# Second sweep of a graph network: residual rows requested one chunk earlier, TensorE's maxima steps moved behind later score groups

**Trace summary.** How to read it: one execution, slowest core, us unless ns; L and a number is a source line. 1 busy time by engine, 2 the same in 40 slices (tenths; PEclk the granted TensorE clock), 3 DMA queues, 4 the chain that set the end, 5 groups by cost and what they waited for, 6 DMA issues and landing times. The chain is left out here.

```text
span 4528.9 us, 75426 instructions
## 1 busy us (share of the span) xinstructions
PE 3448.6 (76%) x19146; PEld 2674.6 (59%) x19147; DVE 1900.2 (42%) x6965; ACT 1604.3 (35%) x3258; POOL 3095.4 (68%) x3340
## 2 busy tenths in 40 slices
PE   1477677777767677675878888888888888888887
PEld 1356555555555555553666666666666666666665
DVE  5333222222222222223555555555555554545544
ACT  5433222222222222223434334334334334343343
POOL 7467777777777777774766666666666666666662
PEclk5566555555555655656999999999999999899998
DMA  5223323333233232333444434444434434444442
GB/s 159 66 75 85 80 76 80 78 77 80 75 80 79 77 80 75 80 79 85 124 112 115 118 115 115 117 115 116 117 113 117 118 110 120 109 116 117 114 115 67
DMA packets 390323, 446.83 MB, mean 99 GB/s; under 512 B 111896, under 2 KB 314862, under 8 KB 390256
## 3 DMA queue, kind: packets, MB, share of 16 engines
q0 software_dynamic: 100352, 205.72, 18.3%
q1 hardware_dynamic: 276940, 233.83, 17.4%
q10 hardware_dynamic: 12964, 6.53, 0.5%
HBM read 387.58 MB, written 58.21 MB: 98 GB/s over the span
## 5 line engine op out<-in xcount | busy, mean ns | idle before, releaser
L513 POOL DMA_INDIRECT attention_t<-source_rows,attention_idx x1552 | 1536.1, 990 | 493.9 <-issue 492.8
L513 POOL DMA_INDIRECT gin_hs<-h_rows,gin_idx x1472 | 1407.0, 956 | 435.8 <-issue 435.8
L678 PE MATMUL gin_sums<-gin_hot,gin_hs 128*128 128x40 f32 x3136 | 684.8, 412 | 0.0
L678 PEld LDWEIGHTS gin_sums<-gin_hot,gin_hs 128*128 128x128 f32 x3136 | 670.3, 329 | 22.4 <-issue 21.7
L1206 ACT ACTIVATE attention_tT<-attention_pre_ps 128x512 f32<-128x512 f32 x392 | 234.0, 597 | 1229.1 <-PE attention_pre_ps L1096 1229.0
L1096 PE MATMUL attention_pre_ps<-attention_evT,attention_w_edge 128*128 128x512 f32 x784 | 466.6, 681 | 2.6 <-DMA attention_evT<-in_edge_attr_cols 2.6
L1119 PE MATMUL attention_sc_q<-attention_qw,attention_tT 128*128 x3136 | 419.0, 278 | 0.0
L1119 PEld LDWEIGHTS attention_sc_q<-attention_qw,attention_tT 128*128 128x128 f32 x3136 | 400.1, 200 | 0.0
L1153 PE MATMUL attention_sum_ps<-attention_e_hot,attention_t 128*128 128x96 f32 x3136 | 389.1, 284 | 0.0
L1153 PEld LDWEIGHTS attention_sum_ps<-attention_e_hot,attention_t 128*128 128x128 f32 x3136 | 373.1, 199 | 12.3 <-issue 0.2
L1351 DVE TENSOR_TENSOR attention_masked<-attention_masked,attention_row_bank 128x80 f32<-128x80 f32 x784 | 126.3, 230 | 596.0 <-PE attention_row_bank L1141 595.7
(11 more groups left out here) (184 smaller groups left out, 5417.9 us busy)
## 6 DMA issues: line engine op xcount, KB each, us to landing
attention_evT<-in_edge_attr_cols SPq DMA_DIRECT2D x196, 512.0 KB
attention_t<-source_rows,attention_idx POOLq DMA_INDIRECT x1552, 2.6
gin_hs<-h_rows,gin_idx POOLq DMA_INDIRECT x1472
attention_qw<-qk_cols SPq DMA_DIRECT2D x98, 160.0 KB
attention_cw<-qk_bias_cols SPq DMA_DIRECT2D x98, 132.0 KB
attention_fade<-fades SPq DMA_DIRECT2D x98, 132.0 KB
gin_x<-in_x SPq DMA_DIRECT2D x98, 128.0 KB
residual_rows<-gin_r SPq DMA_DIRECT2D x98, 128.0 KB, 2.0
```

Source lines behind the costliest of these rows:

```text
L513: gp.indirect_dma_start(out=out[:, k, :], out_offset=None, in_=rows[:, :], compute_op=op, in_offset=bass.IndirectOffsetOnAxis(ap=idx[:, k: ...
L678: mm = pe.matmul(sums[j][:, bass.ds(off, WIN)], hs[bk.k][:, k, :], hot[j][:, k, :], start=False, stop=True, skip_group_check=True)
```

**Starting point.**

| what | value |
|---|---|
| time, median of three | 4536.91 us |
| profiled execution: time, span | 4530.53 us, 4528.9 us |
| busy PE / PEld / DVE | 3448.6 / 2674.6 / 1900.2 us |
| busy ACT / POOL | 1604.3 / 3095.4 us |
| window 2600 to 4400 us: PE / POOL / DVE | 1510.45 / 1180.45 / 934.29 us |
| granted TensorE clock in that window | 0.92 of full speed |

**Task.**

```python
def _L1_gnn_ref(x, edge_index, edge_type, edge_vector, gamma, beta, Wt, bt, Wq, bq, Wk, bk, Wv, bv):
    ...
    x_j = h[src]
    x_i = h[dst]
    t = jax.nn.gelu(jnp.concatenate([x_j, edge_vector], axis=1) @ Wt + bt, approximate=False)
    q = x_i @ Wq + bq
    k = t @ Wk + bk
    attn = jnp.sum(k * q, axis=-1, keepdims=True)
    attn = attn * edge_type / d_sqrt
    m = jax.ops.segment_max(attn, dst, num_segments=N_NODES)
    e = jnp.exp(attn - m[dst])
    s = jax.ops.segment_sum(e, dst, num_segments=N_NODES)
    a = e / (s[dst] + EPS_SM)
    msg = a * (t @ Wv + bv)
    aggr = jax.ops.segment_sum(msg, dst, num_segments=N_NODES)
    return residual + jax.nn.gelu(aggr, approximate=False)
```

**Modification.** On SyncE's queue the store of a chunk moves to the front of the step, ahead of the loads, and the request for residual rows at the end of the step is for the chunk of four steps ago where it was for that of five steps ago. On TensorE the turn of the maxima of the chunk before (`turn_scores`) moves from behind quad 0's row turn to behind quad 0's scores; the turn of the block maxima (`spread_maxima`) and the end products move from behind quad 0's scores to behind quad 1's.

```diff
                     def step(f, mid, late, last, c4, c5, c6):
+                        if c6:
+                            store(c6)
                         if f:
                             loads(f)
                         if last:
                             spread_fade(last)
-                        if c6:
-                            store(c6)
-                        if c5:
-                            own_rows(c5)
+                        if c4:
+                            own_rows(c4)
                     over_stages(sp, step, 7, 2 * PEEL)
...
                             load_offsets(pe, pe_regs[f.k], g, f.c)
                             turn_rows(f, 0)
+                            turn_rows(f, 1)
+                            turn_gelu(f, 0)
+                            scores(f, 0)
                         if mid:
                             turn_scores(mid)
                         if f:
-                            turn_rows(f, 1)
-                            turn_gelu(f, 0)
-                            scores(f, 0)
+                            turn_rows(f, 2)
+                            turn_gelu(f, 1)
+                            scores(f, 1)
                         if mid:
                             spread_maxima(mid)
                         if e:
                             end_products(e)
                         if f:
-                            turn_rows(f, 2)
-                            turn_gelu(f, 1)
-                            scores(f, 1)
                             turn_rows(f, 3)
                             turn_gelu(f, 2)
                             scores(f, 2)
```

**Outcome.** The edit saved 7.4% of the run time.

The changed kernel took 4198.82 us (4195.03 to 4206.09) against 4534.43 us (4527.91 to 4538.68) for the kernel before in the same comparison: a ratio of 0.9263, 95% interval 0.9245 to 0.9281.

A forecast was written before the change was run, and what follows sets the result against it. It took a ring through VectorE and TensorE as the bound, with GpSimd's 21.05 us next: 21.55 us per chunk, 2.75 us less, times 98 chunks, 270 us off 4537, gives 4267 us, range 4210 to 4365.

The forecast's parts named there:

- a ring: Second sweep, 98 chunks of about 24.3 us: no engine is full, and VectorE and TensorE wait on each other's lateness.
- The two waits are the same lateness and do not add: VectorE's 2.3 us per chunk for residual rows and TensorE's 2.9 us for pair maxima; the change should remove the 2.9.
- About 1 us of slow-clock work per chunk: TensorE's edge product after the idle time took 1.91 us a pair, usually 1.02; about 1 us per chunk should go.
- TensorE's ring: TensorE's path per chunk after the change: 24.3 - 2.9 - 1.0 + 0.6 + 0.4 = 21.4 us.
- The wait for quad 0's gelu adds 0.6 us: TensorE's quad 1 must now wait for ScalarE's gelu of quad 0, adding 0.60 us per chunk.
- the end's gelu 0.4 us: The end's gelu comes closer behind its products, adding an estimated 0.4 us per chunk to TensorE's ring.
- GpSimd's gathers need 21.05 us per chunk, so at most 3.3 us can be won: Second sweep: gathers with issue gaps take 21.05 us per chunk, almost as high as TensorE's ring, capping the gain.
- Two near limits cost 0.15 us more: With TensorE's ring and GpSimd both near 21 us, the chunk was taken as 21.55 us, 2.75 us less.
- The rival, that index lists asked for behind the store would delay the gathers: On SyncE's queue: gathers start 1 us later per chunk, nothing else won, about 4635 us; chance of slower 0.04.

**Why the prediction was right about the cause and wrong about the size.**

**Main cause.** The kernel before went round a ring: residual rows landed late, VectorE's maxima came late, TensorE stood still for them (2.91 us per chunk) and then often worked at half clock (1.5 us per chunk). The change takes TensorE's pause and the slow work behind it out of the chunk, and the sweep falls onto the next limit, GpSimd's gathers. Per chunk (2,048 edges) in the steady part of the second sweep: 24.44 us before, 20.74 us after. GpSimd then waits for 3 us in 1,500, and with four of sixteen gathers left out of the changed kernel the chunk takes 20.55 us: the gathers hold it, by 0.19 us.

Six kernels in the same 1,500 us (2600 to 4100), in us per chunk: totals of the trace divided by the chunks in it, which the gathers count. Idle is the chunk less TensorE's busy time, clock the mean clock granted to TensorE (1.00 is full speed), time the whole launch:

| kernel | chunk | TensorE busy | TensorE idle | waits for maxima | VectorE waits for rows | clock | time |
|---|---|---|---|---|---|---|---|
| before | 24.44 | 20.50 | 3.94 | 2.91 | 2.32 | 0.93 | 4534 |
| only SyncE's order changed | 21.11 | 19.45 | 1.66 | 0.34 | 0 | 0.97 | 4226 |
| only TensorE's order changed | 21.26 | 19.36 | 1.90 | 0.03 | 2.16 | 0.98 | 4245 |
| both (the change) | 20.74 | 19.00 | 1.74 | 0 | 0 | 0.99 | 4199 |
| both, a quarter of the gathers left out | 20.55 | 18.82 | 1.73 | 0 | 0 | 1.00 | 4175 |
| before, a quarter of the gathers left out | 23.81 | 20.30 | 3.51 | 2.51 | 1.80 | 0.93 | 4462 |

The stretch itself, before and after (length, busy us of PE, PEld, DVE, ACT and POOL, granted clock, DMA share, GB/s):

```profile
2600.00:4100.00 1500.00, 1258.35 (x8615) 989.62 (x8613) 777.11 (x2583) 597.33 (x987) 983.40 (x1044) 0.93 0.41 115
```

```profile
2600.00:4100.00 1500.00, 1374.01 (x10101) 1093.56 (x10100) 912.59 (x3029) 695.30 (x1156) 1157.47 (x1229) 0.99 0.48 135
```

**"The two waits are the same lateness and do not add": right, and shown.** The forecast took VectorE's wait for the residual rows and TensorE's wait for the maxima as one delay on one ring. With only SyncE's order changed (store first, rows asked for a chunk earlier) the kernel took 304 us less, with only TensorE's order changed 285 us less, with both 336 us less. Requesting the rows earlier removes the lateness; giving TensorE other work first hides it. With only TensorE's order changed VectorE still waited 2.16 us per chunk for the rows, and the chunk was 0.52 us longer than with both. Nor does GpSimd's floor merely cap a larger sum: if the two gains (3.33 and 3.18 us per chunk) added up, the ring would take 17.9 us, and with a quarter of the gathers left out it took 20.55.

**"About 1 us of slow-clock work per chunk": too small, it was 1.5 us.** This is the largest mis-sized term on TensorE's ring. It was read from one pair of edge products, 1.91 us against 1.02. But all the matmuls that TensorE did in the 3.6 us behind that pause were slow, and the groups showed it. The edge products' group, before (2600 to 4400 us) and after (2600 to 4100 us):

```profile
L1096 PE MATMUL attention_pre_ps<-attention_evT,attention_w_edge 128*128 128x512 f32 x588 | 350.2, 682 | 0.0
```

```profile
L1096 PE MATMUL attention_pre_ps<-attention_evT,attention_w_edge 128*128 128x512 f32 x578 | 295.9, 594 | 0.0
```

Per chunk (the totals of 2600 to 4400 us before over 73.6 chunks, and of 2600 to 4100 us after over 72.3) the edge products went from 4.76 to 4.09 us, the turns (transposes) of the rows from 2.83 to 2.56, the turns of the maxima from 0.86 to 0.60, the turns back from 2.63 to 2.44, the scores from 4.28 to 4.12. In all TensorE's busy time fell from 20.50 to 19.00 us per chunk with the same matmuls: two fifths of the 3.7 us gained. In the chunk that was read, the granted clock was 0.53 on average for 3.6 us behind the pause, and 1.00 in the same places after the change. Read microsecond by microsecond it is 0.50 from 3512 to 3515 us, the lower of TensorE's two levels (1.2 of 2.4 GHz). It does not fall behind every pause: of the 61 waits for the maxima between 2600 and 4100 us, 46 have a mean clock below 0.8 in the 6 us behind them, and the other 15 have 0.98 or 1.00. The mean clock gives an estimate of the cost without a second run: 0.93 from levels of 0.5 and 1 is 14% of the time at the lower one, 3.4 us of a chunk, of which work that takes twice as long loses up to 1.7 us. That the pause brings the clock down is borne out by the kernel with only SyncE's order changed: it leaves TensorE's order as it was, shortens the wait from 2.91 to 0.34 us per chunk, and the mean clock rises from 0.93 to 0.97, the busy time falls by 1.05 us. The Trainium skill, "TensorE: Matmul & The Clock Gate", section "What's actually happening", names 1.2 GHz for an idle or cold array and 2.4 GHz for a busy one; the two levels in the trace agree.

**"The wait for quad 0's gelu adds 0.6 us, the end's gelu 0.4 us": the first right, the second too large.** A quad is 512 of the chunk's edges. The first, TensorE's wait for ScalarE before quad 1, measured 0.69 us. The second, for the gelu of finished nodes, stood on no row. On ScalarE it comes before the copies that TensorE needs next, so it would show in TensorE's wait for these copies, which went from 0.62 to 0.74 us per chunk, so 0.1 us. The wait for the block maxima, 0.18 us per chunk before, also went and was not in the sum. With these sizes the forecast's own sum for TensorE's ring is 24.44 - 2.91 - 1.50 + 0.69 + 0.12 - 0.18 = 20.66 us where it said 21.4; with a quarter of the gathers left out, so that GpSimd sets no limit, it measured 20.55.

**"GpSimd's gathers need 21.05 us per chunk, so at most 3.3 us can be won": this is the step that put the time below the range.** The 3.3 us times 98 chunks are 323 us, or 4214 us, about the low end of the range; the kernel measured 4199. It was the right next limit, at the wrong height: 20.74 us, and 3.7 us were won in the steady sweep. The floor had been taken from busy time and gaps of a GpSimd that still waited once in every chunk, as if the gaps were its own. (The same rows divided by the 73.6 chunks that the gathers count give 21.16 us.) Per chunk the gaps fell from 5.12 to 4.70 us, which is all of the difference. GpSimd's timeline shows where most of it was (start us, us, instruction, idle before): the first gather of a chunk, in the kernel before and in the changed one.

```profile
3506.82 0.18 POOL L507 TENSOR_TENSOR spare<-ones 1x1 f32<-1x1 f32 x1 [2.79 <-PE attention_sum_ps L1153]
3507.48 0.97 POOL L513 DMA_INDIRECT attention_t<-source_rows,attention_idx  x1 [0.48 <-issue]
```

```profile
3511.95 0.18 POOL L507 TENSOR_TENSOR spare<-ones 1x1 f32<-1x1 f32 x1
3512.28 0.98 POOL L513 DMA_INDIRECT attention_t<-source_rows,attention_idx  x1 [0.15 <-issue]
```

Behind a wait the first gather starts 0.48 us after the marker instruction (L507, a 1x1 product with which GpSimd begins a chunk once its waits are over); without one, 0.15 us. On the timelines of the 1,500 us it is 0.47 to 0.49 us in all 62 chunks before and 0.14 to 0.16 us in all 72 after, which is 0.33 of the 0.42 us. The gather itself did not change (990 ns before, 989 after, and 996 with a quarter of the gathers gone). The Trainium skill, "Perfetto Trace Analysis", section "DMA Instruction — SWDGE (GPSIMD)", says that the profiler's end of such an instruction is the end of its descriptors' generation, not of the transfer; the trace agrees: in the kernel before the gathered rows landed 2.6 us (median) after the gather was issued, where the instruction took 0.99 us.

**"Two near limits cost 0.15 us more": not seen.** The forecast put 0.15 us on top of its 21.4 us for TensorE's ring, since GpSimd stood close to it, and took 21.55 us per chunk. The changed kernel runs at GpSimd's 20.74 us, with GpSimd waiting for 3 us in 1,500. The chunk before was also a little longer than read: 74 waits in 1,800 us were counted as chunks and gave 24.3 us, the gathers count 24.44. One error went the other way: the forecast multiplied the steady gain by all 98 chunks. 3.7 us times 98 would be 363 us, and 336 were won, because chunks at both ends of the sweep gain less; the first three took 18 to 21 us in the kernel before already.

**The rival, that index lists asked for behind the store would delay the gathers: its mechanism is there, its cost is not.** The forecast priced this way to a slower kernel at about 4635 us. In the changed kernel the queue does wait for VectorE's sum, 102.5 + 22.2 us in 1,500. But GpSimd, now busy all the time, reaches the end of a chunk after the list has landed: its waits for lists fell from 43.7 us to 1.8 us in the window. Only when a quarter of the gathers was left out did it wait for lists, 4.4 us per chunk, and even that did not hold TensorE.

What stays open: the trace books the last 0.19 us between the changed kernel and the one with fewer gathers as TensorE's busy time (19.00 against 18.82 us) at a granted clock of 0.99 against 1.00. Most of it lies in the weighted sums, 287.4 us against 277.7 for the same 2,304 matmuls. Whether the gathers act there through short waits that lower the clock, or through their traffic, was not separated. Nor were the two moves on SyncE's queue (the store to the front, the request a chunk earlier), or the two on TensorE (the pair maxima, the block maxima with the end products).

**What to carry to other kernels.**

Price a pause of TensorE as the pause plus the slow work behind it, and read the second from the mean granted clock or from all groups' busy time per chunk, not from one pair: here 2.9 us of waiting came with 1.5 us of slow matmuls. When a wait goes round a ring through two engines, bringing the data earlier and giving the waiting engine other work are substitutes (304 and 285 us alone, 336 us together), and one of them is most of it. Read the floor that the next engine sets without the gaps that its own waits cause: here 20.74 us, not 21.05. Count chunks by something that happens a fixed number of times in each.

**What the runs showed of the hardware that was not expected.**

With a quarter of the gathers left out of the kernel before, an unrelated transfer of 128 KB, the residual rows, landed in 2.7 instead of 3.2 us (medians from request to landing), with the DMA engines' mean share at 0.38 instead of 0.41. That landing was on the ring, and the kernel took 68 us less of 4530, although GpSimd itself had been waiting before. A GpSimd gather that follows a wait starts about 0.3 us later than one that follows without a wait (0.48 against 0.15 us behind the same marker instruction). With only SyncE's order changed that marker instruction took 0.49 instead of 0.20 us on average, and in 66 of 71 chunks it ended just behind a VectorE instruction beside it. TensorE's clock fell behind 46 of 61 pauses of 1.4 to 4.4 us and stayed up behind the other 15.
